# Softmax denominators on TensorE: products with a column of ones in place of four transposes and a sum over the free axis

## The chip, the cores and the metric

The kernel runs on all 8 cores of one Trainium2 chip as one program; each core computes an eighth of the output rows. The metric is device time in microseconds (us) of the slowest core. The engines are named as in the profile: PE is TensorE (PEld are its weight loads), DVE is VectorE, ACT is ScalarE, POOL is GpSimd, SP is SyncE.

## The reference

A layer of graph attention with eight heads over 2048 nodes with 256 features, with a residual and a layer norm, all in fp32:

```
n, d = x.shape                       # 2048, 256
h = Wq.shape[1] // d                 # 8 heads
q = (x @ Wq).reshape(h, n, d)
k = (x @ Wk).reshape(h, n, d)
v = (x @ Wv).reshape(h, n, d)
a = jnp.einsum('hnd,hmd->hnm', q, k) * d ** (-0.5)
a = a + spatial_encoding + edge_encoding          # both are adj
mask = spatial_encoding == 0.0
a = jnp.where(mask, -1000000.0, a)
a = jax.nn.softmax(a, axis=-1)
a = jnp.where(mask, 0.0, a)
out = jnp.einsum('hnm,hmd->hnd', a, v)
out = out.transpose(1, 0, 2).reshape(n, h * d)
x = _layernorm(x + out @ Wout)
```

The reshape does not split columns into heads: head h owns the 256 rows of x from h*256 on, and each of its 2048 "nodes" is one such row with one block of 256 weight columns.

## The kernel before

Each core takes every eighth node of every head as queries, so 256 queries (ROWS) against 2048 keys for each of 8 heads. Keys lie on the partitions and queries on the free axis: a score tile is 128 keys x 512, two blocks of 256 queries. Heads are worked in pairs (PAIR = 2), so there are four head groups (PAIRS = 4), and each group takes four steps (GROUPS = 4), 16 steps in all. Large products use fp32r operands split into a high and a low part, three matmuls for one product (`product`, L588, L589 and L590 of the profile).

Work on each step: PE makes a group of key-side weights ("g"), then scores ("s"); DVE adds the bias (L844) and keeps a running maximum (L851); DVE subtracts the shift (L883), ACT exponentiates; ACT and POOL or DVE split the probabilities; POOL adds the exponentials of all steps into `running_sum` (L467); PE multiplies the probabilities with x ("t") and the result with the value weights ("o") into `ot_acc`.

What this case is about is done once for each head group, four times in all. When a group's four steps have been exponentiated, "sumfold" leaves in `running_sum[:, h, 0, :]`, for each head h of the pair, a tile of 128 key partitions x 256 queries whose sum over the partitions is the softmax denominator of a query. The item "sums" brings it to a layout with queries on the partitions. `queries_first` transposes the four 128x128 tiles (two heads, two tiles of queries) with the identity matrix on PE (L760) into one bank of PSUM, and `sum_over_keys` on DVE (L893) reduces each 128 wide quarter along the free axis to `exp_sum`, 128x4. `denom` on DVE (L898, L900, L901) adds the masked part and inverts; `add_output` (L924) scales the products of a head with it. `queries_first` is also what "top" and "shift" use for the running maxima; each of those is four transposes for a head group too.

The order of work on every engine is one list, ITEMS, written out in `schedule()`. Each engine walks that list and issues its own part, in order. Results of PE go to a ring of five PSUM banks (RING), in order of the list; a bank may be written again when `bank_free` has counted its reader. In the first three groups "sums" follows the last "t" products of a step and precedes the scores of a step (groups one and two) or the transposes of "top" (group three). In the last group it stands three "o" items into the last step, and what follows on PE is the fourth "o" item and then the output products of the last pair:

```
items += sums_of(t) + a + [("sumfold", last)] + o[:3] + [("sums", last), ("ot", last, 0), ("denom", last),
                                                         o[3], ("start", last), ("ot", last, 1)]
```

Other places that the prediction speaks of: the warm-up of PE (L765) multiplies plain fp32 128x128 tiles, 11 times; `first_query` (L611) multiplies plain fp32 tiles, 128x128 with 128x256, 8 times; `count_masked` (L750) multiplies bf16 128x128 tiles with two columns of ones. `split_weighted` (L905) makes the low part of a pair's accumulated product on DVE after ACT has made the high part (L576).

Of the kernel before, what the change touches and what calls it, by code (L numbers as in the profile page):

```python
# [6 lines left out]
ALU = mybir.AluOpType  # L7
ACT = mybir.ActivationFunctionType
AX = mybir.AxisListType
# [4 lines left out]
P = 128  # L14
# [7 lines left out]
TILES = ROWS // P  # L22
BANK = 512
PAIR = 2
# [30 lines left out]
BOTH = (0, 1)  # L55
# [171 lines left out]
def build(nc, first, operands, x_res, adj, out):  # L227
# [3 lines left out]
    with ExitStack() as ctx:  # L231
        def sb(name, shape, dt=F32):
            return ctx.enter_context(nc.sbuf_tensor(name, shape, dt))

        def sem(name):
            return ctx.enter_context(nc.semaphore(name))
# [16 lines left out]
        running_sum = sb("running_sum", [P, PAIR, 2, ROWS])  # L253
        y = sb("y", [P, TILES, HIDDEN])
        masks = ([y[:, i, :].bitcast(BF16) for i in range(TILES)]
                 + [running_sum[:, h, b, :].bitcast(BF16) for h in range(PAIR) for b in range(2)])
        ones = sb("ones", [P, 2], BF16)
        ident = sb("ident", [P, P])
        spin = running_max[:, 0, 0, 0:P]
        unmasked = sb("unmasked", [P, 4])  # L260
# [5 lines left out]
        exp_sum = sb("exp_sum", [P, 4])  # L266
# [24 lines left out]
        bias_ready = sem("bias_ready")  # L291
        spin_ready = sem("spin_ready")
        eps_ready = sem("eps_ready")
        ident_ready = sem("ident_ready")
        bank_full = sem("bank_full")
        hi_ready = sem("hi_ready")
        bank_free = sem("bank_free")
# [24 lines left out]
        def bank_of(x):  # L322
            return ring[:, BANK_NO[x] % RING, :]
# [261 lines left out]
        def _(pe):  # L585
# [18 lines left out]
            def first_query(x):  # L604

                h = x[2]
                pe.wait_ge(*loaded(LOAD_NO["wq", 0]))
                pe.wait_ge(*loaded(LOAD_NO["xt", h]))
                for m in range(KC):
                    for kc in range(KC):  # L610
                        last = nc.tensor.matmul(two(bank_of(x))[:, m, :],  # L611
                                                two(raw_of(LOAD_NO["wq", 0]))[:, kc, m * P:(m + 1) * P],
                                                two(raw_of(LOAD_NO["xt", h]))[:, kc, :], start=kc == 0, stop=kc == KC - 1)
                return last

            def first_groups(b):

                pe.wait_ge(hi_ready, HI_NO["q", 0, 0] + 1)
                pe.wait_ge(split_hi_ready, SPLIT_NO[LOAD_NO["wk", b]] + 1)
                pe.wait_ge(bank_free, max(BANK_NO["g", 0, b, KC - 1] - RING, 0) + 1)  # L620

                def rest():
                    wait_for_split(pe, LOAD_NO["wk", b])
                    pe.wait_ge(bank_free, BANK_NO["q", 0, 0] + 1)
                high_then_rest([(two(bank_of(("g", 0, b, ec)))[:, 0, :],
                                 lambda part, kc, ec=ec: wk_split[:, part, kc, b * HIDDEN + ec * P:b * HIDDEN + (ec + 1) * P],
                                 lambda part, kc: qt[:, part, kc, 0:ROWS]) for ec in range(KC)], rest)

            def query(x):
                p, m = x[1:]  # L630
                kind = "early" if p == 1 else "xt"
                if m == 0:
                    wait_for_split(pe, LOAD_NO["wq", 0])
                    wait_for_split(pe, LOAD_NO[kind, PAIR * p])
                    wait_for_split(pe, LOAD_NO[kind, PAIR * p + 1])
                for kc in range(KC):
                    last = product(bank_of(x), lambda part: wq_split[:, part, kc, m * P:(m + 1) * P],
                                   lambda part: early_xt(part)[:, kc, :] if p == 1 else xt[:, part, kc, :],
                                   kc == 0, kc == KC - 1)
                return last  # L640
# [83 lines left out]
            def start_outputs(p):  # L724

                pe.wait_ge(ot_ready, p * KC + 1)
                for i in range(TILES):
                    for h in range(PAIR):
                        wait_for_split(pe, LOAD_NO["wout", p * PAIR + h])
                        pe.wait_ge(bank_free, BANK_NO["out", p, h, i] - RING + 1)  # L730
                        output_part(("out", p, h, i), 0)
# [23 lines left out]
            def queries_first(dst, tile, heads):  # L755

                for n, h in enumerate(heads):
                    for i in range(TILES):
                        at = (n * TILES + i) * P
                        last = nc.tensor.transpose(dst[:, at:at + P], tile[:, h, 0, i * P:(i + 1) * P], ident[:, :])  # L760
                return last

            pe.wait_ge(spin_ready, 1)
            for _ in range(WARM_UP):
                nc.tensor.matmul(ring[:, RING - 1, 0:P], spin[:, :], spin[:, :], start=True, stop=True)  # L765
            for x in ITEMS:
                if x[0] in BANKED and BANK_NO[x] >= RING:
                    pe.wait_ge(bank_free, BANK_NO[x] - RING + 1)
                if x[0] == "q" and x[1] == 0:
                    first_query(x).then_inc(bank_full, 1)  # L770
                elif x[0] == "q":
                    query(x).then_inc(bank_full, 1)
                elif x[0] == "first":
                    first_groups(x[1])
                elif x[0] == "g":
                    group(x).then_inc(bank_full, 1)
                elif x[0] == "s":
                    score(x).then_inc(bank_full, 1)
                elif x[0] == "t":
                    transfer(x).then_inc(bank_full, 1)  # L780
                elif x[0] == "o":
                    weigh(x)
                elif x[0] == "top":
                    pe.wait_ge(max_ready, CHAINS.index(x[1:]) + 1)
                    queries_first(bank_of(x), running_max, x[2]).then_inc(bank_full, 1)
                elif x[0] == "sums":
                    pe.wait_ge(sums_ready, x[1] + 1)
                    queries_first(bank_of(x), running_sum, BOTH).then_inc(bank_full, 1)
                elif x[0] == "shift":
                    pe.wait_ge(top_ready, CHAINS.index(x[1:]) + 1)  # L790
                    queries_first(shift_row[:, x[2][0] * ROWS:(x[2][-1] + 1) * ROWS], running_max, x[2]
                                  ).then_inc(shift_full, 1)
                elif x[0] == "count":
                    count_masked(x[1])
                elif x[0] == "start":
                    start_outputs(x[1])
                elif x[0] == "out":
                    output(x).then_inc(bank_full, 1)
# [3 lines left out]
        def _(dve):  # L802
            nc.vector.memset(spin[:, :], 1.0).then_inc(spin_ready, 1)
            nc.vector.memset(eps[:, :], EPS).then_inc(eps_ready, 1)
            steps_done = [0]

            def settled(ins):
# [80 lines left out]
                nc.vector.tensor_tensor(pt[:, c, 1, :], scores[:, chunk_slot(s, c), :], pt[:, c, 0, :].bitcast(F32),  # L888
                                        ALU.subtract).then_inc(pt_ready["dve"], 1)

            def sum_over_keys(x):
                dve.wait_ge(bank_full, BANK_NO[x] + 1)
                nc.vector.tensor_reduce(exp_sum[:, :], bank_of(x).rearrange("p (a b) -> p a b", a=4), AX.X, ALU.add  # L893
                                        ).then_inc(bank_free, 1)

            def invert_denominators(p):
                dve.wait_ge(masked_exp_ready, p + 1)
# [36 lines left out]
            for x in ITEMS:  # L934
                if x[0] == "split" and splitter(x[1]) == "dve":
                    split_load(x[1])
                elif x[0] in SPLIT and ("rest", *x) not in ITEMS:
                    lo_part(x)
                elif x[0] == "rest":
                    lo_part(x[1:])  # L940
                elif x[0] == "mask":
                    make_mask(x[1])
                elif x[0] == "s":
                    bias_scores(x)
                elif x[0] == "peak":
                    peak(*x[1:])
                elif x[0] == "fold":
                    fold_max(x[2])
                elif x[0] == "top":
                    find_top(x)  # L950
                elif x[0] == "cut":
                    shift_scores(*x[1:])
                elif x[0] == "lo" and LOWS_ON[x[1]] == "dve":
                    lo_probability(*x[1:])
                elif x[0] == "sumfold" and x[1] == PAIRS - 1:
                    last_sums()
                elif x[0] == "sums":
                    sum_over_keys(x)
                elif x[0] == "denom":
                    invert_denominators(x[1])  # L960
                elif x[0] == "ot":
                    split_weighted(*x[1:])
                elif x[0] == "out":
                    add_output(x)
                    if x[1] == PAIRS - 1 and x[2] == 1:
                        variance(x)
# [40 lines left out]
```

## Time and profile before

| | us |
|---|---|
| median of 3 runs | 395.69 (395.64 to 396.16) |
| time of the profiled execution | 395.9 |
| span of its slowest core (core 4) | 394.1 |
| spans of the eight cores | 392.6 to 394.1 |
| PE busy in the span | 386.4, 98% |
| DVE busy | 270.2, 69% |
| POOL busy | 196.0, 50% |
| ACT busy | 178.5, 45% |

The span runs from the first to the last instruction of a core; the profiled execution's own time is 1.8 us longer. The chain of work that ended last is on PE for 93% of the span. A matmul's row in the profile is longer than the distance to the next one, since matmuls are pipelined: the distance from start to start, or the length of a piece in the chain, says what one costs. Where one start is recorded early, the next one corrects it. The page gives the granted clock as 9 tenths or more in every slice, and core 4 has a mean of 0.998.

### The profile page before, as it was taken

To read this page: it belongs to the slowest core of one execution; us is meant where nothing else is said; L and a number is where in the kernel's file an instruction comes from. 1 tells how busy PE (TensorE), PEld (TensorE's weight loads), DVE (VectorE), ACT (ScalarE), POOL (GpSimd) and SP (SyncE) were. 2 spreads that over 40 slices of the span, in tenths; PEclk is the share of its full clock that TensorE was granted. 3 is DMA by queue.
4 is the path that set the end of the run, shared out by engine and by line. 5 is a ranking of instruction groups with operands and counts; after the bars stand their busy time and mean duration, and the time that the engine had idled before them with its cause. 6 is when DMAs were issued, how large, how long until landed. Compare 5 with 4: busy or idle time off the path is not lost.

```text
span 394.1 us, 4862 instructions; the slowest of 8 cores (392.6 to 394.1 us)
## 1 busy us (share of the span) xinstructions
PE 386.4 (98%) x1798; PEld 320.2 (81%) x1798; DVE 270.2 (69%) x397; ACT 178.5 (45%) x324; POOL 196.0 (50%) x133
## 2 busy tenths in 40 slices
PE   8999999999999999999999999999999999999993
PEld 8888877888888888888888888888888888878883
DVE  1787798956666587864857467786575659986555
ACT  2733317827163425734435243771615241775632
POOL 0484413693769521882654820678190942034350
PEclk9999999999999999999999999999999999999999
DMA  7833002220200121100000012010000001000000
GB/s 209 298 88 72 2 0 81 55 52 3 52 29 8 47 67 42 27 29 0 0 2 0 0 33 75 27 52 3 2 0 1 2 0 53 3 0 0 2 0 27
DMA packets 7638, 14.19 MB, mean 36 GB/s; under 512 B 832, under 2 KB 1344, under 8 KB 7616
## 3 DMA queue, kind: packets, MB, share of 16 engines
q1 hardware_dynamic: 7616, 13.90, 12.7%
q8 instruction: 14, 0.23, 0.3%
q14 instruction: 8, 0.07, 0.1%
HBM read 13.63 MB, written 0.26 MB: 35 GB/s over the span
## 4 chain that ended last, share of the span: by engine, by line
PE 93%; DVE 4%; ACT 1%; issue 0%; POOL 0%; DVEq 0%; ACTq 0%
PE ring L588 23%; PE ring L590 22%; PE ring L589 22%; PE ot_acc L588 7%; PE ot_acc L590 7%; PE ot_acc L589 7%; PE ring L765 1%; PE ring L611 1%; PE ring L760 1%; DVE running_max L851 1%; DVE y L924 1%; DVE scores L844 1%; DVE pt L888 0%; DVE tt L822 0%; DVE scores L883 0%; PE shift_row L760 0%
## 5 line engine op out<-in xcount | busy, mean ns | idle before, releaser
L479 POOL TENSOR_TENSOR pt<-scores,pt 128x512 fp32r<-128x512 f32 x44 | 70.3, 1627 | 55.5 <-ACT pt L548 55.5
L822 DVE SCALAR_TENSOR_TENSOR tt<-ring,tt 128x512 fp32r<-128x512 f32 x72 | 49.6, 689 | 35.9 <-ACT tt L535 35.7
L822 DVE SCALAR_TENSOR_TENSOR gt<-ring,gt 128x512 fp32r<-128x512 f32 x56 | 38.3, 690 | 49.8 <-ACT gt L535 49.7
L535 ACT ACTIVATE gt<-ring 128x512 fp32r<-128x512 f32 x56 | 33.0, 595 | 83.7 <-PE ring L590 83.7
L535 ACT ACTIVATE tt<-ring 128x512 fp32r<-128x512 f32 x72 | 42.8, 598 | 61.1 <-PE ring L590 61.0
L467 POOL TENSOR_TENSOR running_sum<-running_sum,scores 128x1024 f32<-128x1024 f32 x23 | 55.2, 2399 | 11.9 <-DVE pt L888 10.9
L844 DVE TENSOR_TENSOR scores<-ring,bias 128x512 f32<-128x512 f32 x64 | 43.3, 689 | 14.1 <-PE ring L590 12.2
L588 PE MATMUL ot_acc<-tt,wv_split 128*128 128x512 f32 x128 | 50.4, 394 | 0.2 <-DVE tt L822 0.2
L588 PE MATMUL ring<-qt,wk_split 128*128 128x512 f32 (+1 forms) x128 | 50.0, 391 | 0.2 <-POOL wk_split L446 0.2
L588 PE MATMUL ring<-pt,xr 128*128 128x512 f32 x128 | 49.9, 390 | 0.0
L590 PE MATMUL ot_acc<-tt,wv_split 128*128 128x512 f32 x128 | 49.9, 390 | 0.0
L589 PE MATMUL ring<-pt,xr 128*128 128x512 f32 x128 | 49.8, 389 | 0.0
L590 PE MATMUL ring<-pt,xr 128*128 128x512 f32 x128 | 49.8, 389 | 0.0
L589 PE MATMUL ot_acc<-tt,wv_split 128*128 128x512 f32 x128 | 49.8, 389 | 0.0
L590 PE MATMUL ring<-qt,wk_split 128*128 128x512 f32 (+1 forms) x128 | 49.4, 386 | 0.0
L589 PE MATMUL ring<-qt,wk_split 128*128 128x512 f32 (+1 forms) x128 | 49.4, 386 | 0.0
L588 PE MATMUL ring<-gt,xt 128*128 128x512 f32 x112 | 43.8, 391 | 0.0
L590 PE MATMUL ring<-gt,xt 128*128 128x512 f32 x112 | 43.6, 389 | 0.0
L589 PE MATMUL ring<-gt,xt 128*128 128x512 f32 x112 | 43.6, 389 | 0.0
L540 ACT ACTIVATE scores<-scores 128x512 f32<-128x512 f32 x64 | 37.5, 624 | 11.3 <-DVE scores L883 11.1
L883 DVE TENSOR_TENSOR scores<-scores,shift_row 128x512 f32<-128x512 f32 x64 | 41.1, 679 | 1.9 <-PE shift_row L760 1.6
L851 DVE TENSOR_TENSOR running_max<-running_max,scores 128x1024 f32<-128x1024 f32 x24 | 40.1, 1671 | 0.8
(130 smaller groups left out, 625.4 us busy)
## 6 DMA issues: line engine op xcount, KB each, us to landing
raw<-operands SPq DMA_DIRECT2D x28, 256.0 KB, 2.8
scores<-operands SPq DMA_DIRECT2D x11, 256.0 KB, 6.3
bias<-adj SPq DMA_DIRECT2D x8, 256.0 KB, 9.2
scores<-first SPq DMA_DIRECT2D x2, 512.0 KB, 4.3
y<-x_res SPq DMA_DIRECT2D x1, 256.0 KB, 3.3
out<-y SPq DMA_DIRECT2D x2, 128.0 KB, 2.1
```

What stands on the lines that cost most here:

```text
L467: nc.gpsimd.tensor_tensor(running_sum[:, :, :, :], slots_of(s, 0) if first else running_sum[:, :, :, :], slots_of(s, kt), ALU.add).then_in ...
L479: nc.gpsimd.tensor_tensor(pt[:, c, 1, :], scores[:, chunk_slot(s, c), :], pt[:, c, 0, :].bitcast(F32), ALU.subtract).then_inc(pt_ready["po ...
L535: nc.scalar.activation(dst[0], src, ACT.Copy, scale=factor).then_inc(hi_ready, 1)
L540: nc.scalar.activation(scores[:, k, :], scores[:, k, :], ACT.Exp, scale=2.0).then_inc(exp_ready, 1)
L588: nc.tensor.matmul(dst, lhs(1), rhs(0), start=first, stop=False)
L589: nc.tensor.matmul(dst, lhs(0), rhs(1), start=False, stop=False)
L590: return nc.tensor.matmul(dst, lhs(0), rhs(0), start=False, stop=last)
L611: last = nc.tensor.matmul(two(bank_of(x))[:, m, :], two(raw_of(LOAD_NO["wq", 0]))[:, kc, m * P:(m + 1) * P], two(raw_of(LOAD_NO["xt", h])) ...
L822: nc.vector.scalar_tensor_tensor(out=dst[1], in0=src, scalar=factor, in1=dst[0].bitcast(F32), op0=ALU.mult, op1=ALU.subtract).then_inc(ban ...
L844: nc.vector.tensor_tensor(scores[:, n, :], bank_of(x), bias[:, k, :], ALU.add).then_inc(bank_free, 1)
L851: settled(nc.vector.tensor_tensor(running_max[:, hs, :, :], slots_of(s, 0)[:, hs] if first else running_max[:, hs, :, :], slots_of(s, kt)[ ...
L883: nc.vector.tensor_tensor(two(scores[:, k, :]), two(scores[:, k, :]), row, ALU.subtract).then_inc(shifted, 1)
```

## The change

The transposes of "sums" and the reduction on DVE go. In their place PE multiplies each of the four 128x128 tiles of `running_sum`, as the stationary operand and in plain fp32, with a 128x1 column of ones, and gets the sum over the partitions for 128 queries as one column of PSUM. Four such products fill four columns of the bank; DVE copies these four columns to `exp_sum`. The column of ones is set once at the start by DVE, with a semaphore for it. The transposes of "top" and "shift" stay.

```diff
+        column = sb("column", [P, 1])
...
+            def sum_over_keys(x):
+
+                if x[1] == 0:
+                    pe.wait_ge(column_ready, 1)
+                for h in range(PAIR):
+                    for i in range(TILES):
+                        n = h * TILES + i
+                        last = nc.tensor.matmul(bank_of(x)[:, n:n + 1], running_sum[:, h, 0, i * P:(i + 1) * P],
+                                                column[:, :], start=True, stop=True)
+                return last
...
                 elif x[0] == "sums":
                     pe.wait_ge(sums_ready, x[1] + 1)
-                    queries_first(bank_of(x), running_sum, BOTH).then_inc(bank_full, 1)
+                    sum_over_keys(x).then_inc(bank_full, 1)
...
+            nc.vector.memset(column[:, :], 1.0).then_inc(column_ready, 1)
...
-            def sum_over_keys(x):
+            def take_sums(x):
                 dve.wait_ge(bank_full, BANK_NO[x] + 1)
-                nc.vector.tensor_reduce(exp_sum[:, :], bank_of(x).rearrange("p (a b) -> p a b", a=4), AX.X, ALU.add
-                                        ).then_inc(bank_free, 1)
+                nc.vector.tensor_copy(exp_sum[:, :], bank_of(x)[:, 0:4]).then_inc(bank_free, 1)
```

The two lists of instructions agree but for these places. On PE, at the sums of the first head group (the last products "t" of a step, the sums, the first scores "s"), before:

```order
L589 MATMUL ring<-pt,xr 128x512
L590 MATMUL ring<-pt,xr 128x512
L760 MATMUL ring<-ident,running_sum 128x128 [waits sums_ready,bank_free]
L760 MATMUL ring<-ident,running_sum 128x128 x3
L588 MATMUL ring<-gt,xt 128x512 [waits bank_free]
L589 MATMUL ring<-gt,xt 128x512
```

and of the changed kernel (its L591 and L592 are L589 and L590 of before, its L590 is L588):

```order
L591 MATMUL ring<-pt,xr 128x512
L592 MATMUL ring<-pt,xr 128x512
L772 MATMUL ring<-column,running_sum 128x1 [waits column_ready,sums_ready,bank_free]
L772 MATMUL ring<-column,running_sum 128x1 x3
L590 MATMUL ring<-gt,xt 128x512 [waits bank_free]
L591 MATMUL ring<-gt,xt 128x512
```

The place on PE and the neighbours stay; only the four instructions are others. The same holds at the other three places. On DVE, at the sums of the last head group, between the fold of `running_sum` and the inversion, before:

```order
L913 TENSOR_TENSOR running_sum<-running_sum 128x2x256 [waits dve_step]
L893 TENSOR_REDUCE exp_sum<-ring 128x4 [waits bank_full]
L905 SCALAR_TENSOR_TENSOR tt<-ot_acc,tt 128x512 [waits ot_hi_ready]
L898 TENSOR_TENSOR masked_part<-masked,masked_exp 128x4 [waits masked_exp_ready]
L900 TENSOR_TENSOR denom<-masked_part,exp_sum 128x4 [waits bank_free,dve_step]
```

and of the changed kernel:

```order
L926 TENSOR_TENSOR running_sum<-running_sum 128x2x256 [waits dve_step]
L907 COPY exp_sum<-ring 128x4 [waits bank_full]
L918 SCALAR_TENSOR_TENSOR tt<-ot_acc,tt 128x512 [waits ot_hi_ready]
L911 TENSOR_TENSOR masked_part<-masked,masked_exp 128x4 [waits masked_exp_ready]
L913 TENSOR_TENSOR denom<-masked_part,exp_sum 128x4 [waits bank_free,dve_step]
```

The copy stands where the reduction stood, still ahead of the low part of the accumulated product (L905 before, L918 after) and of the sum that reads `exp_sum`. DVE has one more instruction, the memset of the column, at its start.

## Rows read from the trace of the kernel before

**Rows 1.** The page: span, PE and DVE busy, and the chain that ended last

```profile
span 394.1 us, 4862 instructions; the slowest of 8 cores (392.6 to 394.1 us)
...
PE 386.4 (98%) x1798; PEld 320.2 (81%) x1798; DVE 270.2 (69%) x397; ACT 178.5 (45%) x324; POOL 196.0 (50%) x133
...
PE 93%; DVE 4%; ACT 1%; issue 0%; POOL 0%; DVEq 0%; ACTq 0%
```

**Rows 2.** Waits of PE; us in total, times, longest

```profile
PE ring L765 <- DVE running_max L803: 1.0, 1, 1.0
...
PE ring L760 <- DVE running_max L857: 0.2, 1, 0.2
```

**Rows 3.** Timeline around the first sums; start us, us, engine line op

```profile
136.24 0.40 PE L590 MATMUL ring<-pt,xr 128*128 128x512 f32 x1
136.48 0.60 PE L760 MATMUL ring<-ident,running_sum 128*128 128x128 f32 x4
...
136.81 0.19 PEld L588 LDWEIGHTS ring<-gt,xt 128*128 128x128 f32 x1
...
136.92 0.19 PEld L589 LDWEIGHTS ring<-gt,xt 128*128 128x128 f32 x1
137.15 0.39 PE L589 MATMUL ring<-gt,xt 128*128 128x512 f32 x1
```

**Rows 4.** Pieces of the chain that ended last; start us, us

```profile
49.84 0.40 PE ot_acc L750 x16
...
330.21 0.87 PE ring L760 x8
...
382.83 0.23 PE ot_acc L590
383.06 0.44 PE ring L760 x4
...
385.38 0.12 PE ring L590
```

**Rows 5.** Loads and matmuls by line; duration ns min/median/max, first and last start

```profile
L760 PEld LDWEIGHTS ring<-ident,running_sum x16: 138/139/143, 136.2 to 383.1; 128*128 128x128 f32 x16
L611 PEld LDWEIGHTS ring<-scores x16: 190/190/337, 5.7 to 9.6; 128*128 128x128 f32 x16
L750 PEld LDWEIGHTS ot_acc<-ones,y x16: 95/96/100, 27.2 to 50.1; 128*128 128x128 bf16 x16
```

**Rows 6.** Timeline of the plain fp32 products at the start

```profile
4.83 1.27 PE L765 MATMUL ring<-running_max 128*128 128x128 f32 x5
...
5.89 1.06 PE L611 MATMUL ring<-scores 128*128 128x256 f32 x2
...
8.27 1.46 PE L611 MATMUL ring<-scores 128*128 128x256 f32 x6
```

**Rows 7.** DVE groups by shape; busy us, mean ns, idle before

```profile
L893 DVE TENSOR_REDUCE exp_sum<-ring 128x4 f32<-128x512 f32 x4 | 2.7, 684 | 1.3 <-PE ring L760 1.3
L872 DVE TENSOR_TENSOR top<-maxima,floor 128x4 f32<-128x4 f32 x4 | 0.7, 163 | 0.1
```

**Rows 8.** Timeline from the last sums to the last outputs

```profile
383.54 0.69 DVE L893 TENSOR_REDUCE exp_sum<-ring 128x4 f32<-128x512 f32 x1 [1.34 <-PE ring L760]
...
384.50 0.40 PE L590 MATMUL ot_acc<-tt,wv_split 128*128 128x512 f32 x1
384.88 0.19 PEld L588 LDWEIGHTS ring<-wout_split,tt 128*128 128x128 f32 x1 [0.41 <-DVE tt L905]
...
384.93 0.60 ACT L576 ACTIVATE tt<-ot_acc 128x512 fp32r<-128x512 f32 x1 [1.23 <-PE ot_acc L590]
...
385.63 0.69 DVE L905 SCALAR_TENSOR_TENSOR tt<-ot_acc,tt 128x512 fp32r<-128x512 f32 x1 [0.33 <-ACT tt L576]
```

**Rows 9.** Timeline where DVE sets the pace after the third sums

```profile
334.54 1.28 DVE L883 TENSOR_TENSOR scores<-scores,shift_row 128x512 f32<-128x512 f32 x2 [0.61 <-PE shift_row L760]
...
346.04 0.50 PE L588 MATMUL ot_acc<-tt,wv_split 128*128 128x512 f32 x1 [0.21 <-DVE tt L822]
```

More of the change, by code:

```diff
@@ L293, in build @@
         eps_ready = sem("eps_ready")
+        column_ready = sem("column_ready")
         ident_ready = sem("ident_ready")
@@ L957, in _ @@
                 elif x[0] == "sums":
-                    sum_over_keys(x)
+                    take_sums(x)
                 elif x[0] == "denom":
```

## Prediction

> **What bounds the kernel now.** I read the page first, then the waits of PE, then the timeline of PE around the sums, the chain that ended last, and the rows of forms like the new ones. PE is busy for 386.4 us of a span of 394.1 us, and the chain is on PE for 93% of it [rows 1]. PE's waits are four, 1.6 us in all, 1.0 of them at the start and 0.2 each of the others [rows 2]. So nearly every nanosecond that PE is given to do at the sums, or spared there, comes out at the end, and work taken from DVE (69% busy) counts only where PE waits for DVE.
>
> **What four transposes cost.** In the timeline the last L590 ahead of the sums starts at 136.24 and the second product behind them at 137.15 [rows 3], 0.91 us. Two 512 wide matmuls take 2 x 0.23 of that, since such a piece of the chain is 0.23 long [rows 4], and 0.45 is left for the transposes. The chain gives 0.44 at the last sums and 0.87 for eight transposes in the third group [rows 4]. I take 0.44, or 0.11 for one.
>
> **What four products with a column cost.** The trace has no plain fp32 product with one column, so its price is built from the nearest rows. The first question is how many passes one makes. The plain fp32 products of L611 are 8 in the code and 16 in the trace, each with a load of its own [rows 5]. The transposes are 4 x 4 in the code and 16 in the trace: one load each. So a head group gets 8 loads and 8 matmuls in place of 4 and 4.
>
> The second question is what one pass costs when its matmul has almost no columns. Then the load of the next weights has nothing to hide behind. Bounds, from below: the bf16 products of L750, 128x128 with two columns, take 0.40 for 16 [rows 4], 0.025 each, with a load whose record is 96 ns. The plain fp32 load has a record of 190 ns, the transposes' load 139 ns [rows 5]. So the load of an fp32 pass is not the short one, and not the transposes' either. From above: the whole record, 0.19, if nothing of one load overlaps the next.
>
> Three rows narrow it. (a) An exposed load with a record of 0.19: behind the transposes, L588's load starts at 136.81 and that of L589 at 136.92 [rows 3]. A following load starts as the matmul ahead of it does, so the exposed load held PE for 0.11. (b) The 256 wide matmuls of the outputs, each with such a load, are 0.12 apart [rows 4]. The load cannot need more. (c) Plain fp32 itself: L611's passes with 256 columns are 0.43 apart at 5.89 ((1.06 - 0.63) / 1, the last one's record being 0.63 long) and (1.46 - 0.38) / 5 = 0.216 apart at 8.27; the passes of L765 with 128 columns, just ahead, are (1.27 - 0.42) / 4 = 0.2125 apart [rows 6]. They were run in the stretch where L611's took twice as long as later, so the same pass with its load would later take about 0.107, an estimate by halving. A pass with one column in place of 128 can't need more than that.
>
> So a pass costs 0.107 to 0.12, and I take 0.112, nearest to (a): 8 x 0.112 = 0.90 for a head group. The first of the loads is hidden behind the 512 wide matmul ahead, as before; the load of the matmul behind is exposed, as it was behind the transposes. Against 0.44 that is +0.46 for a head group, **+1.84 us** for four. With 0.107 it is 8 x 0.107 - 0.44 = 0.42, +1.7; with 0.12 it is 0.52, +2.1.
>
> The Trainium skill bears on the choice between the ends. "TensorE: Matmul & The Clock Gate", section "Weight-path perf modes — Fast Weight Load (FWL) and DoubleRow", has a quick load of weights that serves 128 wide weights unless they are FP32. That is a rule against this change: the products with two columns of ones that this kernel already has are in bf16, and their price would not carry over. By the rule the new passes keep the long load, as I take it; without it, 8 x 0.025 = 0.20 would make the sum -1.0 us.
>
> **DVE.** The reduction takes 684 ns and the copy of 128x4 about as much as another operation of 128x4, 163 ns [rows 7]: about 0.5 us less for each head group, 2.1 in all. It lies beside PE's work. In the first two groups PE waits for nothing behind it. In the third the DVE is idle for 0.61 ahead of its first shift (L883), for the shift row that PE makes in its own order [rows 9]; so DVE's earlier end only lengthens that idle time, and PE's 0.46 passes on to the DVE chain that ends in PE's wait at 346.04. In the last group PE waits for DVE: its next matmul could start at 384.50 + 0.23 = 384.73 and its load is at 384.88 [rows 8]. DVE was late by the reduction, at 383.54 and 0.69 long, which stands ahead of L905. With the copy that wait of 0.15 goes. But the second half of the outputs hangs on the end of the fourth "o" item, on ACT's high part at 384.93 and on the DVE's L905 at 385.63 [rows 8], all of which PE delays by 0.46 in full; the first half, begun at 384.73 + 0.46 = 385.19, has 12 matmuls of 0.12 and is done by 386.63, before the second half can begin (385.63 + 0.69 + 0.46 = 386.78 and a little). So the gain there is nothing, and PE's 0.46 arrives. If that were wrong it would be worth 0.15.
>
> **At no cost:** the memset of 128x1 at DVE's start (its whole price is below 0.17, that of an operation of 128x4 [rows 7], and PE's first products wait for the memset ahead of it, not for it); the additional semaphore, waited for once by PE and set in the first microseconds; the later release of `running_sum` to POOL and of the ring's bank, which come 0.46 later with the matmuls (the bank, with the shorter copy behind them, at about the same time as before): no wait of PE in the trace names POOL's sums or the reader of that bank. Without that cover each would cost up to 0.46 for a group.
>
> **The sum.** 395.9 for the profiled execution, + 1.84, is 397.7. That execution lies 0.2 above the median of 395.69, so against the median the forecast is **397.5 us**.
>
> **The rivals.**
>
> *No change: the new passes load as the transposes do.* The transposes' record of a load is 51 ns shorter than that of a plain pass [rows 5]. If the 0.11 of a transpose is its 128 columns and not its load, the load alone could take 0.11 - 0.05 = 0.06 there, and with both halves of a weight taken at that pace 8 x 0.06 = 0.48, +0.04 for a group, +0.2 in all: 395.9. Against it: the records of L611, plain fp32, have 190, not 139. Chance 0.08.
>
> *Faster: the passes run as those of L750.* 0.025 each, 8 x 0.025 - 0.44 = -0.24 for a group, -1.0 in all: 394.7. It is faster by over 0.2% as soon as a pass takes less than (0.44 - 0.2) / 8 = 0.03, and faster at all below 0.055. For it: the matmul itself is as short as there. Against it: the load's record is twice as long, and the halved cadence of an exposed one was 0.11. Chance 0.05.
>
> *Slower still: the loads don't overlap at all.* If a load may start only when the tiny matmul ahead is through, a pass takes its whole record, 8 x 0.19 = 1.52, +1.08 for a group, +4.3 in all: 400.0. Against it: (a) and (b), where records of 0.19 stand 0.11 to 0.12 apart. Chance 0.07.
>
> *Part of it is absorbed.* If PE's later end in the third or the last group falls into one of its waits for DVE there [rows 8, 9], one group's 0.46 is missing, +1.4: 397.1. Against it: both waits hang on chains that begin with PE's own, delayed work. Chance 0.06.
>
> **How the numbers follow.** The forecast has a chance of 0.74 and, with its +1.7 to +2.1 and the spread of runs (395.64 to 396.16 before), a range of its own from 397.1 to 398.1. The absorbed case lies at 397.1. The two together hold 0.80; for what I can't place, between 0.12 and 0.14 for a pass (8 x 0.14 - 0.44 = 0.68, +2.7, 398.4), the range reaches a little further: 396.8 to 398.4. A measurement of this kernel can tell about 0.2% (0.8 us) from no change. Slower by more than that: 0.74 + 0.07 + 0.06, and I give 0.86; within it 0.08 and a little, 0.09; faster 0.05.
>
> **What the profile after would show.** Right: 8 loads and 8 matmuls of the new line for a head group, 32 each; a piece of the chain of about 0.90 at each of the four sums where 0.44 stood; the distance from the L590 ahead to the second product behind them 1.37 in place of 0.91; the records of the new loads at 190 ns; the copy at about 160 ns and DVE's idle time grown; PE's wait at 384.88 gone and that of 346.04 the same. Wrong would be 16 rows in place of 32, load records near 139 or 96, passes at less than 0.06, or a stall of PE behind the sums that the trace of before does not have.

## The result, and the profile after

The changed kernel takes 397.82 us (median of 6 runs, 397.44 to 398.35), the kernel before 395.69: a ratio of 1.005 (95% interval 1.0039 to 1.006), 2.1 us more. Timed again later, beside other experiments, it was 1.0044 (1.0028 to 1.006). The forecast was 397.5, in a range from 396.8 to 398.4. In some executions of any of these kernels the cores of one die show a lower granted clock and the time is 5% longer or more; such executions are left out here and below, and where a batch has no other of the kernel before, its 395.7 us from the other batches stands in.

The page of the changed kernel: span, PE and DVE (busy us, share, instructions) and the chain:

```profile
span 396.1 us, 4895 instructions; the slowest of 8 cores (394.7 to 396.1 us)
...
PE 387.9 (98%) x1814; PEld 321.9 (81%) x1814; DVE 268.4 (68%) x398; ACT 178.6 (45%) x324; POOL 196.0 (49%) x133
...
PE 91%; DVE 4%; DMA 2%; ACT 1%; issue 0%; POOL 0%; SPq 0%; DVEq 0%; ACTq 0%
```

Against [rows 1], PE has 16 matmuls and 16 loads more and is busy for 1.5 us more; DVE is busy for 1.8 us less. The slowest span is 2.0 us longer; the median of the eight spans went from 393.65 to 395.2, 1.6 us.

The new line by itself (duration ns min/median/max, first and last start), and the copy that took the reduction's place (busy us, mean ns, idle before):

```profile
L772 PEld LDWEIGHTS ring<-column,running_sum x32: 187/192/192, 136.8 to 385.4; 128*128 128x128 f32 x32
L772 PE MATMUL ring<-column,running_sum x32: 164/250/250, 137.0 to 385.4; 128*128 128x1 f32 x32
...
L907 DVE COPY exp_sum<-ring 128x4 f32<-128x4 f32 x4 | 0.6, 154 | 1.7 <-PE ring L772 1.7
```

Sixteen products are 32 passes, each with a load of 0.19, as those of L611 in [rows 5]. The copy takes 154 ns.

The timeline at the first sums, to lay beside [rows 3] (this kernel's L592 is L590 there, its L590 and L591 are L588 and L589):

```profile
136.82 0.39 PE L592 MATMUL ring<-pt,xr 128*128 128x512 f32 x1
136.82 1.08 PEld L772 LDWEIGHTS ring<-column,running_sum 128*128 128x128 f32 x8
137.05 0.95 PE L772 MATMUL ring<-column,running_sum 128*128 128x1 f32 x8
...
137.94 0.19 PEld L591 LDWEIGHTS ring<-gt,xt 128*128 128x128 f32 x1
138.18 0.40 PE L591 MATMUL ring<-gt,xt 128*128 128x512 f32 x1
```

From 136.82 to 138.18 are 1.36 us, where it was 0.91: 0.45 more. Take off the two wide matmuls (0.46) and 0.90 is left, 8 x 0.112.

The chain there, and at the last sums with what follows:

```profile
137.21 0.79 PE ring L772 x8
138.00 0.35 PE ring L590
...
384.91 0.79 PE ring L772 x8
385.69 0.35 PE ot_acc L590
```

The chain puts 0.79 on the new line, seven of the eight exposed loads by my reading, and the last one, 0.12, on the wide matmul behind it, which is 0.35 long and not 0.23. 0.79 + 0.12 - 0.44 is +0.47. The same two pieces stand at the second sums.

The third sums are different. The transposes of the maxima stand behind them, and then "o" products. The chain there, and, of the kernel before, the piece behind the 0.87 of [rows 4] with two rows of the timeline:

```profile
331.80 0.79 PE ring L772 x8
332.59 0.50 PE ring L762 x4
333.08 0.23 PE ot_acc L590
```

```profile
331.08 0.37 PE ot_acc L588
...
330.22 1.35 DVE L822 SCALAR_TENSOR_TENSOR tt<-ring,tt 128x512 fp32r<-128x512 f32 x2
...
330.95 0.19 PEld L588 LDWEIGHTS ot_acc<-tt,wv_split 128*128 128x128 f32 x1
```

That is 1.52 where 0.87 + 0.37 = 1.24 stood, so +0.28 and not +0.47. From start to start (the last product ahead to the second "o" product) it is 1.74 us where it was 1.47, on all eight cores within 0.01. The kernel before had a wait here: its first "o" product is 0.37 long in the chain and not 0.23, and it begins 0.05 us behind the end of the first of the two L822 (half of 1.35 behind 330.22), as it does at its other wait for L822, at 346.04. PE's waits do not list it, since the row of the matmul ahead (0.60 for four transposes, from 330.48) still runs when it ends. So 0.14 us of PE's longer work at the third sums fell into this wait. Another 0.05 is saved because the twelve passes and transposes take 0.79 + 0.50 = 1.29 and not 0.90 + 0.44; why is not shown. The four places together give 3 x 0.46 + 0.27 = 1.65 us.

PE's waits (us in total, times, longest):

```profile
PE ring L778 <- DVE running_max L816: 1.0, 1, 1.0
PE ring L613 <- DMA scores<-first: 0.7, 1, 0.7
PE ring L590 <- POOL wk_split L448: 0.2, 1, 0.2
PE ring L762 <- DVE running_max L871: 0.2, 1, 0.2
PE ot_acc L590 <- DVE tt L836: 0.2, 1, 0.2
```

Four are those of before. The wait of 0.7 for the first transfer is of this core and execution: three cores of the kernel before show one too, of 0.2 to 0.6. It may be part of why the slowest span grew by more than the median one.

The last group, beside [rows 8]:

```profile
385.73 0.16 DVE L907 COPY exp_sum<-ring 128x4 f32<-128x4 f32 x1 [1.69 <-PE ring L772]
385.81 0.68 DVE L918 SCALAR_TENSOR_TENSOR tt<-ot_acc,tt 128x512 fp32r<-128x512 f32 x1
...
387.24 0.60 ACT L578 ACTIVATE tt<-ot_acc 128x512 fp32r<-128x512 f32 x1 [1.70 <-PE ot_acc L592]
...
388.75 0.19 PEld L590 LDWEIGHTS ring<-wout_split,tt 128*128 128x128 f32 x1 [0.32 <-issue]
```

The outputs' first half no longer waits for DVE. The stall shows up ahead of the second half instead, which hangs on ACT at 387.24, and that on PE's fourth "o" item.

### The profile page after: what moved, and what is told of

It is laid out like the page before. It is cut to its first block, busy times and chain, and to the rows that moved or that the text cites. A ratio compares the mean times of both kernels' runs of the same rounds, so it can differ in the third digit from the quotient of the medians.

```text
span 396.1 us, 4895 instructions; the slowest of 8 cores (394.7 to 396.1 us)
## 1 busy us (share of the span) xinstructions
PE 387.9 (98%) x1814; PEld 321.9 (81%) x1814; DVE 268.4 (68%) x398; ACT 178.6 (45%) x324; POOL 196.0 (49%) x133
## 4 chain that ended last, share of the span: by engine, by line
PE 91%; DVE 4%; DMA 2%; ACT 1%; issue 0%; POOL 0%; SPq 0%; DVEq 0%; ACTq 0%
PE ring L590 23%; PE ring L592 22%; PE ring L591 22%; PE ot_acc L590 7%; PE ot_acc L592 7%; PE ot_acc L591 7%; DMA scores<-first 2%; PE ring L772 1%; DVE running_max L865 1%; DVE y L937 1%; DVE scores L858 1%; PE ring L762 1%; PE ring L613 0%; DVE pt L902 0%; DVE tt L836 0%; DVE scores L897 0%
## 5 line engine op out<-in xcount | busy, mean ns | idle before, releaser
L858 DVE TENSOR_TENSOR scores<-ring,bias 128x512 f32<-128x512 f32 x64 | 43.3, 690 | 16.0 <-PE ring L592 14.3
L590 PE MATMUL ot_acc<-tt,wv_split 128*128 128x512 f32 x128 | 50.4, 394 | 0.2 <-DVE tt L836 0.2
L590 PE MATMUL ring<-qt,wk_split 128*128 128x512 f32 (+1 forms) x128 | 49.9, 390 | 0.2 <-POOL wk_split L448 0.2
L590 PE MATMUL ring<-pt,xr 128*128 128x512 f32 x128 | 49.9, 390 | 0.0
L592 PE MATMUL ot_acc<-tt,wv_split 128*128 128x512 f32 x128 | 49.9, 390 | 0.0
L591 PE MATMUL ring<-pt,xr 128*128 128x512 f32 x128 | 49.9, 390 | 0.0
L591 PE MATMUL ot_acc<-tt,wv_split 128*128 128x512 f32 x128 | 49.8, 389 | 0.0
L592 PE MATMUL ring<-pt,xr 128*128 128x512 f32 x128 | 49.8, 389 | 0.0
L592 PE MATMUL ring<-qt,wk_split 128*128 128x512 f32 (+1 forms) x128 | 49.5, 386 | 0.0
L591 PE MATMUL ring<-qt,wk_split 128*128 128x512 f32 (+1 forms) x128 | 49.4, 386 | 0.0
L590 PE MATMUL ring<-gt,xt 128*128 128x512 f32 x112 | 43.9, 392 | 0.0
L592 PE MATMUL ring<-gt,xt 128*128 128x512 f32 x112 | 43.6, 389 | 0.0
L591 PE MATMUL ring<-gt,xt 128*128 128x512 f32 x112 | 43.6, 389 | 0.0
```

What stands on the lines that cost most here:

```text
L590: nc.tensor.matmul(dst, lhs(1), rhs(0), start=first, stop=False)
L591: nc.tensor.matmul(dst, lhs(0), rhs(1), start=False, stop=False)
L592: return nc.tensor.matmul(dst, lhs(0), rhs(0), start=False, stop=last)
L858: nc.vector.tensor_tensor(scores[:, n, :], bank_of(x), bias[:, k, :], ALU.add).then_inc(bank_free, 1)
```

## The experiments

Theory: the whole change in time is PE's, and a pass of a plain fp32 product with one column costs one exposed load of weights, 0.11 us. Rivals: a product with few columns has a lower limit of its own; part of the 2.1 us is elsewhere; DVE's half of the change counts.

### One pass in place of two

```diff
-        column = sb("column", [P, 1])
+        column = sb("column", [P, 2], F32R)
...
-  last = nc.tensor.matmul(bank_of(x)[:, n:n + 1], running_sum[:, h, 0, i * P:(i + 1) * P],
+  last = nc.tensor.matmul(bank_of(x)[:, 2 * n:2 * n + 2], qt[:, 0, 0, n * P:(n + 1) * P],
```

> The fold of the exponentials is written as fp32r (into a dead tile) and multiplied with two columns of ones in fp32r, so that a product is one pass with one load in place of two; the sums are rounded to fp32r. Theory of the loads: 4 passes of 0.112 us at a head group are 0.45 us, what the transposes took, so the time is that of the kernel before, 395.7 us (+0 to +0.2), and each new load has a record of 190 ns. Rival, that a product with few columns costs about 0.2 us whatever its passes: +1.8 us stays.

Measured: 1.0001 (0.9988 to 1.0013), the time of the kernel before. Its chain at the first sums:

```profile
136.36 0.34 PE ring L773 x4
136.70 0.34 PE ring L591
```

Four passes, 0.34 + 0.11 = 0.45, what four transposes took. Halving the passes took the whole loss away, so it is not a fixed price for each product. The distance at the third sums is 1.48, as in the kernel before.

### 128 columns in place of one

```diff
-        column = sb("column", [P, 1])
+        column = sb("column", [P, P])
```

The products then fill 128 columns each, and DVE copies every 128th.

> The changed kernel with 128 columns of ones in place of one, all else as it is. Theory of the loads: 128 columns of a pass take about 0.107 us and lie under the next load of 0.112, so the time stays that of the changed kernel, 2 us above the kernel before (+1.8 to +2.3). Rival, that columns add to the load: 8 x 4 passes of some 0.1 us more, +5 us against the kernel before.

Measured: 1.0043 (1.003 to 1.0057), as the changed kernel. In its chain:

```profile
136.88 0.89 PE ring L772 x8
137.77 0.23 PE ring L590
```

0.89 with all eight in it, where it was 0.79 + 0.12 before. Taking 127 of 128 columns away saved nothing: up to 128 columns lie under whatever sets the 0.11 of a pass.

### DVE's half alone

```diff
-  nc.vector.tensor_reduce(exp_sum[:, :], bank_of(x).rearrange("p (a b) -> p a b", a=4), AX.X, ALU.add)
+  nc.vector.tensor_scalar(exp_sum[:, :], bank_of(x)[:, 0:4], 1.0, None, ALU.add)
```

> The kernel before with its transposes, in which DVE reads only 4 columns of the bank in place of reducing 512: the DVE half of the change alone (it leaves out the sum over the free axis, so the denominators are not the sums). Theory: DVE's 0.5 us at each head group lies beside PE, and in the last group the wait of PE of 0.15 us is made up by the second half of the outputs: 395.7 us, within 0.2 of the kernel before. Rival: PE's wait behind the last reduction counts, -0.15 us or more, up to -0.5.

Measured: 0.9999 (0.9989 to 1.0009). DVE reads four columns here and leaves out the sum. The last group shows why it brings nothing:

```profile
383.69 0.69 DVE L904 SCALAR_TENSOR_TENSOR tt<-ot_acc,tt 128x512 fp32r<-128x512 f32 x1
...
384.68 0.28 PE L588 MATMUL ring<-wout_split,tt 128*128 128x256 f32 x1
...
386.38 0.19 PEld L588 LDWEIGHTS ring<-wout_split,tt 128*128 128x128 f32 x1 [0.32 <-issue]
```

DVE begins L904 at 383.69 and not, as L905 of before, at 384.14; PE begins the outputs 0.2 us earlier and waits 0.32 ahead of their second half. The stall moved.

### Five times the products, five times the transposes, twice the products

```diff
+  for _ in range(5):
       last = nc.tensor.matmul(bank_of(x)[:, n:n + 1], running_sum[:, h, 0, i * P:(i + 1) * P],
```

The other two kernels repeat each transpose of the sums five times, and each product twice, in the same way.

> The changed kernel with each of the four products made five times over (same bank, same result): 40 passes at a head group in place of 8, 128 more in all. Theory of the loads at 0.112 us: +14.3 us against the changed kernel, +16.2 to +16.4 against the kernel before, 412 us. With 0.107 it is +13.7, with 0.12 +15.4 against the changed kernel. If the difference for one pass comes out at 0.112 and yet the change costs 2.1 us and not 1.8, the rest (0.3) is not in the passes.

Measured: 422.2 us, 1.0669 (1.0653 to 1.0686): 24.4 more than the changed kernel's 397.8, and not 14.3. The passes themselves are as expected in the first piece of core 6, which is over before that core's clock falls:

```profile
136.44 4.36 PE ring L773 x40
```

(4.36 - 0.79) / 32 = 0.112 a pass. Four times 32 of them are 14.3. The rest comes with a lower clock. Windows of the slowest core, core 0 (its length, then busy time of PE, PEld, DVE, ACT, POOL, then the granted clock, where 1.00 is 2.4 GHz, the DMA share and GB/s):

```profile
139.00:140.00 1.00, 1.00 (x11) 1.00 (x11) 0.00 (x0) 0.00 (x0) 1.00 (x2) 1.00 0.00 0
140.00:141.00 1.00, 1.00 (x8) 1.00 (x8) 0.00 (x0) 0.00 (x0) 0.35 (x1) 0.63 0.83 195
141.00:142.00 1.00, 1.00 (x5) 0.90 (x6) 0.16 (x1) 0.00 (x0) 0.00 (x0) 0.50 0.50 115
...
147.00:148.00 1.00, 1.00 (x5) 0.76 (x4) 0.97 (x2) 0.00 (x0) 0.00 (x0) 0.95 0.00 0
```

PE is busy by the record all the time, with one-column passes from 136.4 on, and the granted clock falls from 2.4 to 1.2 GHz at about 140.6, for some 6 us, in which the wide matmuls start 4 times in a microsecond and not 6. It falls while the passes still run: this core's four pieces of forty are 4.36 to 6.39 us long in the chain. All eight cores have such a stretch at each of the four places, of some 3 to 10 us, and their spans are 415.7 to 420.4: against the median of 395.2 and the 14.3 of the passes, the lower clock costs 6 to 11 us.

> The kernel before with each transpose of the sums made five times over: 20 at a head group, 64 more in all. At 0.11 us each +7.0 us against the kernel before, 402.7 us. It prices a transpose as the run of forty passes priced a pass. If the granted clock falls behind 2.2 us of transposes as it did behind 4.4 us of passes, more than that, and the granted clock in the windows behind them says so.

Measured: 402.4 us (402.35 to 402.62), 6.7 above 395.7. The piece of the chain:

```profile
136.56 2.18 PE ring L761 x20
```

(2.18 - 0.44) / 16 = 0.109 a transpose; 64 of them are 7.0, less the wait of 0.14 at the third sums 6.8, against 6.7 measured. The granted clock stays (1.00 in the windows behind, 0.995 to 0.998 over the cores).

> The changed kernel with each product made twice: 16 passes at a head group, 32 more in all. At 0.109 each, +3.5 us against the changed kernel, 401.2 us, and the granted clock stays as before, since 1.75 us of passes are less than the 2.2 us of transposes behind which it did not fall. Rival: the clock falls here too and the time is above 402.

Measured: 401.7 us (401.38 to 402.46), 1.0154 (1.0138 to 1.0171), 4.1 more than the changed kernel beside it where 3.5 were expected.

```profile
137.02 1.68 PE ring L773 x16
```

(1.68 - 0.79) / 8 = 0.111 a pass, or 3.6 for 32, and the granted clock is 1.00 behind them. The interval of either ratio is 0.6 to 0.7 us to a side, so the 0.5 on top are not resolved. Nothing falls at 16 passes in a row, and the changed kernel has 8.

### The changed kernel again

> The changed kernel as it is, beside the next three. Its four times seven and one loads of 0.109 (4.36 us for 40, measured) make 0.87 us at a head group against 0.44: +1.75 us by the passes alone. First measured at +2.1, with an interval of 1.5 to 2.4. Passes alone: +1.6 to +1.9 here. Rival, some 0.3 us from elsewhere: +2.1 again.

Measured: 1.0044 (1.0028 to 1.006), 397.53 against 395.69 as medians, +1.84. The four places give 1.65 by the traces, and the intervals of both measurements (1.5 to 2.4 and 1.1 to 2.4) hold that. Whether there is a remainder of 0.2 us or more elsewhere isn't shown; the intervals are too wide for it.

### Short loads: bf16

```diff
-  pool.sem_inc(sums_ready, 1)
+  nc.gpsimd.tensor_scalar(running_sum[:, :, 1, 0:P].bitcast(BF16), running_sum[:, :, 0, :], 1.0, None, ALU.mult
+                          ).then_inc(sums_ready, 1)
...
-  last = nc.tensor.matmul(bank_of(x)[:, n:n + 1], running_sum[:, h, 0, i * P:(i + 1) * P], column[:, :], ...
+  last = nc.tensor.matmul(bank_of(x)[:, n:n + 1],
+                          running_sum[:, h, 1, 0:P].bitcast(BF16)[:, i * P:(i + 1) * P], ones[:, 0:1], ...
```

> The folded exponentials are rounded to bf16 by one more operation of POOL (DVE in the last group) and multiplied in bf16 with one column of the bf16 ones, at the places of the changed kernel: the denominators carry the rounding of bf16. Theory of the loads: a bf16 load is short (0.025 us a product, as for the products with two columns in the kernel before), 4 x 0.025 = 0.10 in place of 0.44, -1.3 us against the kernel before, 394.4 us. Rival, that a product with few columns costs its 0.11 or more by itself: +0.

Measured: 395.1 us (394.97 to 395.75, three runs, with none of the kernel before beside them). Against 395.7 that is -0.6, about half of what was expected, and less certain than the others. The timeline of core 4 at the first sums:

```profile
136.10 0.39 PE L593 MATMUL ring<-pt,xr 128*128 128x512 f32 x1
136.33 0.17 PEld L773 LDWEIGHTS ring<-ones,running_sum 128*128 128x128 bf16 x4 [0.26 <-issue]
...
136.42 0.19 PEld L591 LDWEIGHTS ring<-gt,xt 128*128 128x128 f32 x1
...
136.77 0.39 PE L592 MATMUL ring<-gt,xt 128*128 128x512 f32 x1
```

0.67 - 0.46 = 0.21 for four, and not 0.10. The four passes end within 0.1, but the wide matmul behind has a long load, issued at 136.42, that nothing hides. The sum that I made had left this out. It also left out the third sums: the distance there is 1.47 to 1.48 on this run's cores at full clock, as in the kernel before, since the "o" product behind still waits for DVE's low part (L822 in the kernel before). So 3 x (0.21 - 0.44) = -0.7 is what the traces give, beside -0.6 measured. That bf16 passes are short is shown; that their load is the reason is my reading of the records, 96 ns against 190.

> As the bf16 run, but the folded exponentials are cut into a high and a low bf16 part, two bf16 products for each of the four, at the places of the changed kernel. 8 x 0.025 = 0.20 in place of 0.44 makes -0.24 a head group, but the cutting takes two operations behind the fold: POOL's end in the first group moves from 133.9 to about 136.5, just where PE needs it, and in the last group DVE's from 382.2 to about 383.4, 0.5 to 0.6 past PE's place. So -0.7 + 0.3 in all: 395.0 to 395.5 us, with a wait of PE at the last sums.

Measured: 397.1 and 397.3 us, slower than the kernel before by 1.5 where 0.2 to 0.7 less was expected. PE does wait at the last sums (0.47 for DVE), as foreseen. The larger loss is in the third group, ahead of the maxima's transposes:

```profile
328.06 1.17 POOL L481 TENSOR_TENSOR running_sum<-running_sum 128x512 bf16<-128x512 f32 x1
328.07 2.25 DVE L872 TENSOR_TENSOR running_max<-running_max,scores 128x1024 f32<-128x1024 f32 x1
...
331.19 0.63 PE L767 MATMUL ring<-ident,running_max 128*128 128x128 f32 x4 [1.07 <-DVE running_max L878]
```

DVE's running maximum takes 2.25 us beside POOL's subtraction; it took 1.23 in the kernel before with POOL idle. PE waits 1.07 for what follows from it. The Trainium skill ("SBUF — State Buffer", "SBUF: two separate sides") calls the port pair of these two engines "an exclusive lock, not a bandwidth split", for a DVE operation with two SBUF inputs against a POOL operation that reads SBUF; this pair of rows agrees, within what POOL's rough spans can tell: 1.02 us more for DVE beside 1.17 of POOL.

> The two bf16 parts, with the sums moved to where neither PE waits for the cutting nor the path waits for the sums: behind the scores of the step in the first two groups, behind the maxima's transposes in the third, and in the last behind the first half of the outputs, where PE waits for the second half anyway. -0.24 in three groups and -0.44 in the last, where the 0.2 falls into PE's wait: -1.1 to -1.2 us, 394.5 us, faster than both kernels.

Its order: ("sums", p - 1) behind the scores or "top"; at the end `[("ot", last, 0), o[3], ("start", last), ("sums", last), ("ot", last, 1), ("denom", last)]`.

Measured: 397.2 and 397.8 us, no better. The same collision is there, with a wait of 1.1 for DVE at the maxima. At the end I had put DVE's copy ahead of the second L925:

```profile
387.36 0.16 DVE L914 COPY exp_sum<-ring 128x4 f32<-128x4 f32 x1 [1.98 <-PE ring L778]
387.43 0.68 DVE L925 SCALAR_TENSOR_TENSOR tt<-ot_acc,tt 128x512 fp32r<-128x512 f32 x1
388.26 0.36 PE L595 MATMUL ring<-wout_split,tt 128*128 128x256 f32 x1 [0.94 <-DVE tt L925]
```

L925's input had been ready since 386.02 (ACT's 385.42 + 0.60); it stood behind a copy that waited for PE.

### The sums behind the fourth "o" item

```diff
-  o[:3] + [("sums", last), ("ot", last, 0), ("denom", last), o[3], ("start", last), ("ot", last, 1)]
+  o[:3] + [("ot", last, 0), o[3], ("sums", last), ("denom", last), ("start", last), ("ot", last, 1)]
```

> The kernel before with the last head group's sums (transposes and the reduction, then the inversion) one item later, behind the fourth o item, where PE waits for the low part of the accumulated product anyway. The second half of the outputs then hangs on an end that is 0.44 us earlier, but PE comes to it later: -0.2 to -0.3 us against the kernel before, 395.4 to 395.5 us.

Measured: 1.0015 (1.0003 to 1.0028), slower where faster was expected. The chain names it:

```profile
385.10 0.45 PE ring L760 x4
...
385.58 0.69 DVE exp_sum L893
...
386.78 0.70 DVE tt L905
```

Here the 0.69 of the reduction and the inversion stand ahead of the low part that PE waits for, while they were hidden in the old place.

The same place for the sums, with bf16 products and no further operation ahead of them:

```diff
-  tensor_tensor(running_sum[:, :, 0, :], running_sum[:, :, 0, :], running_sum[:, :, 1, :], ALU.add)
+  tensor_tensor(two(folded_of(x[1])), running_sum[:, :, 0, :], running_sum[:, :, 1, :], ALU.add)   # a dead tile, bf16
...
-  last = nc.tensor.matmul(bank_of(x)[:, n:n + 1], running_sum[:, h, 0, i * P:(i + 1) * P], column[:, :], ...
+  last = nc.tensor.matmul(bank_of(x)[:, n:n + 1], folded_of(x[1])[:, n * P:(n + 1) * P], ones[:, 0:1], ...
```

> The fold of the exponentials is written as bf16 at once into a tile that is dead by then, with no further operation of POOL or DVE, four bf16 products with one column, and the last sums one item later as in the run of the moved transposes; the denominators carry the rounding of bf16. Four short products cost 3 x 0.025 and the exposed load of the matmul behind them, 0.11 to 0.13, so 0.20 where four transposes cost 0.44 (the bf16 run showed 0.21): -0.24 in three groups, and -0.4 in the last, where the products fall into PE's wait: -1.1 us, 394.6 us.

Measured: 394.82 us (394.64 to 395.16), 0.998 (0.9969 to 0.999): faster than the kernel before by 0.9 us and than the changed one by 2.7, though its denominators are rounded to bf16 ahead of the sum. Its last group:

```profile
384.07 0.09 PE ring L780 x4
384.17 0.35 PE ring L598
...
384.20 0.16 DVE L915 COPY exp_sum<-ring 128x4 f32<-128x4 f32 x1
```

Four passes are 0.09, the copy is short, and the new place of the sums that harmed the transposes does no harm. It was -0.9 where I expected -1.1: the distance at the third sums is 1.47 here too, so one of the three gains of 0.24 isn't there.

## Why the prediction was right, and where its steps missed

**PE as the bound, DVE's half at nothing: right.** The listed waits are the same in both traces but for the first transfer, and the DVE half alone is 0.9999. The path through the last group was as told: PE's wait at 384.88 went, a stall ahead of the second half grew to 0.32, and PE's longer work arrived in full: from the last wide matmul ahead of the sums to that second half it is 4.23 us (384.52 to 388.75), where it was 3.77 (382.67 to 386.44).

**Two passes for a product: right.** 32 rows for 16 products, and one pass in place of two gave the loss back.

**0.112 a pass: right.** 0.112, 0.112 and 0.111 from 8, 40 and 16 passes. The bounds of 0.107 and 0.12 held it. That the columns cost nothing on top was right as well. That the load is what a pass costs was argued from its record and is not shown: the transposes, with a record of 139 ns, are 0.109 apart too, and no run loaded fewer than 128 columns. A fixed price of any pass with 4-byte operands would give the same numbers. The place was off in one point: I expected a piece of 0.90 in the chain, and it is 0.79 with the last 0.12 in the matmul behind.

**Four times 0.46: wrong at the third sums.** There the new passes cost 0.27 and not 0.46. I counted PE's waits from the list of four and looked for absorbed time only at those, at 346.04 above all. The wait that took 0.14 ends at 330.95, behind the maxima's transposes that follow the sums, and shows only as a piece of 0.37 behind the 0.87 that I read from the chain. So the rival of absorbed work, with a chance of 0.06, was true in part: 0.19 of its 0.46, and not at the waits it named.

**The size: +1.84 against +2.1 (1.5 to 2.4) and +1.8 (1.1 to 2.4).** The sum that the traces bear out is +1.65. The changed kernel's first times lie 0.3 above the forecast and the repeat on it, and that the repeat met it to the hundredth is luck. The rivals of no change and of loads that don't overlap (+4.3) fall. The range of 397.1 to 398.1 for the forecast alone doesn't follow from its terms either: 395.64 + 1.7 and 396.16 + 2.1 are 397.3 and 398.3. The measured 397.8 lies in both.

**The rival of short loads was mispriced.** I gave "faster, as L750" 8 x 0.025 - 0.44 = -0.24 a head group. The bf16 runs show that the load of the matmul behind is exposed after any short product: four cost 0.21, so eight would cost about 0.31, -0.13 a head group. The same 0.11 stands in the forecast's own sum as the eighth load, where it was counted; in the rival it was forgotten. It made three of my later expectations too good.

## What to carry to other kernels

A TensorE product with up to 128 columns cost as much here as one with a single column, so count passes and not columns: in plain fp32 two for each product, 0.22 us, against one of 0.11 for a transpose or an fp32r product, and 0.025 for a bf16 product with one or two columns; and add 0.11 for the exposed load of the wide matmul behind. Work taken from an engine that the bound engine doesn't wait for buys nothing, and where it waits, the stall can just move on to the next hand-over. A list of waits can miss one that is shorter than the matmul row ahead of it runs on: before a change is multiplied by the number of its places, compare the distance from start to start at each of them. Before giving an idle GpSimd an elementwise operation, look at what VectorE does beside it.

## What the runs showed of the hardware that I had not expected

- Forty passes of one column in a row (4.4 us, PE busy by the record throughout) brought a stretch of some 3 to 10 us at 1.2 GHz, toward their end or behind them, on every core and at all four places; 16 passes (1.7 us) and 20 transposes (2.2 us) did not. The price was 10 us in the kernel's time, beside 14.3 for the passes.
- An fp32r pass with two columns costs the same 0.11 as a plain fp32 pass with one; a transpose costs 0.109 though its load's record is 0.14 and not 0.19, so it isn't the length of the record that sets the distance. What does wasn't tried.
